# First attention: the output projection from bfloat16 parts instead of float32

### What does this kernel compute?

```python
v = einsum('nlhd,ed->nlhe', ctx, Wv); k = einsum('nlhd,ed->nlhe', ctx, Wk)   # 77 keys, 16 heads of 32
q = einsum('nlhd,ed->nlhe', layernorm(x), Wq)
energy = where(mask == 0, -1e20, einsum('nqhd,nkhd->nhqk', q, k))
attention = softmax(energy / sqrt(512), axis=3)
out = einsum('nhql,nlhd->nqhd', attention, v).reshape(n, q_len, 512)
x = x + (out @ Wo.T + bo)                  # the product that the change rewrites
```

### What does the change do?

The weights wo are split once into a high and a low bfloat16 part, the high one by ScalarE ahead of its first exponential, the low one by GpSimd after tile 0. For every tile GpSimd splits the mixed rows in the same way in two operations on 128x512. The output product of a tile is then twelve bfloat16 matmuls (for each of four chunks high x high, high x low, low x high) in place of four float32 ones, which the profile shows as eight records.

`PRODUCTS` holds the three pairs of parts that other products of this kernel use already.

```diff
+        wo_parts = sb("wo_parts", [P, 2, CH, D], BF16)
+        mixed_parts = sb("mixed_parts", [P, 2, 2, CH, P], BF16)
...
         @block.gpsimd
         def _(pool):
+            def split_mixed(t):
+                pool.wait_ge(unit_copied, unit["mix", t] + 1)
+                if t >= 2:
+                    pool.wait_ge(out_ready, t - 1)
+                parts = mixed_parts[:, t % 2, :, :, :]
+                nc.gpsimd.tensor_copy(parts[:, 0, :, :], mixed_t[:, t % 2, :, :]).then_inc(mixed_high, 1)
+                pool.wait_ge(mixed_high, t + 1)
+                nc.gpsimd.tensor_tensor(parts[:, 1, :, :], mixed_t[:, t % 2, :, :], parts[:, 0, :, :], ALU.subtract
+                                        ).then_inc(mixed_low, 1)
+
             pool.wait_ge(bo_in, 16)
             for t in range(NT):
+                if t >= 2:
+                    split_mixed(t - 2)
                 for half in range(2):
...
                 nc.gpsimd.tensor_tensor(core.x[:, t, :], core.x[:, t, :], bo[:, :], ALU.add).then_inc(bo_added, 1)
+                if t == 0:
+                    pool.wait_ge(wo_high, 1)
+                    nc.gpsimd.tensor_tensor(wo_parts[:, 1, :, :], wo[:, :, :], wo_parts[:, 0, :, :], ALU.subtract
+                                            ).then_inc(wo_low, 1)
+            for t in range(NT - 2, NT):
+                split_mixed(t)
...
             def output(t):
-                pe.wait_ge(unit_copied, unit["mix", t] + 1)
+                pe.wait_ge(mixed_low, t + 1)
                 if t >= 1:
                     pe.wait_ge(out_added, t)
                 for c in range(CH):
-                    last = nc.tensor.matmul(out[:, :], mixed_t[:, t % 2, c, :], wo[:, c, :],
-                                            start=(c == 0), stop=(c == CH - 1))
+                    for a, d in PRODUCTS:
+                        last = nc.tensor.matmul(out[:, :], mixed_parts[:, t % 2, a, c, :], wo_parts[:, d, c, :],
+                                                start=(c == 0 and a == d == 0),
+                                                stop=(c == CH - 1 and (a, d) == PRODUCTS[-1]))
                 last.then_inc(out_ready, 1)
...
                 if step == 3:
-                    pe.wait_ge(weights_in, 16)
+                    pe.wait_ge(wo_low, 1)
...
                 act.wait_ge(unit_ready, u + 1)
                 if t >= 2:
-                    act.wait_ge(out_ready, t - 1)
+                    act.wait_ge(mixed_low, t - 1)
                 nc.scalar.activation(mixed_t[:, t % 2, :, :], bank(u)[:, :].rearrange("p (c n) -> p c n", c=CH),
                                      ACT.Copy).then_inc(unit_copied, 1)
...
             turned(0)
+            act.wait_ge(weights_in, 16)
+            nc.scalar.activation(wo_parts[:, 0, :, :], wo[:, :, :], ACT.Copy).then_inc(wo_high, 1)
             for step in range(NT + 2):
```

More of the change, by code:

```diff
@@ L364, in attention0 @@
         probs_ready = sem("probs_ready"); unit_ready = sem("unit_ready"); unit_copied = sem("unit_copied")
+        wo_high = sem("wo_high"); wo_low = sem("wo_low"); mixed_high = sem("mixed_high"); mixed_low = sem("mixed_low")
         out_ready = sem("out_ready"); out_added = sem("out_added"); stats_made = sem("stats_made")
```

### Where does the old version spend its time?

One profiled execution on the slowest core, in us unless ns is written; L12 is line 12 of the kernel. 1 busy time (PEld: TensorE's weight loads), 2 busy tenths in 40 slices (PEclk: granted clock), 3 DMA queues, 4 the chain that ended last, 5 costly groups with the idle time before them and its releaser, 6 DMA issues.

```text
span 2696.4 us, 43468 instructions
## 1 busy us (share of the span) xinstructions
PE 2290.3 (85%) x14611; PEld 1165.8 (43%) x14791; DVE 1539.0 (57%) x2416; ACT 1026.8 (38%) x1628; POOL 1204.0 (45%) x1011
## 2 busy tenths in 40 slices
PE   8799984666666579999996599999999999999990
PEld 5466652232322235555553244444444444444440
DVE  4589978888888657777788622232323322332226
ACT  2365647887888554555554111111111111111110
POOL 0334432776788723455557650060534602361205
PEclk9799996888898779999998799999999999999995
DMA  6400005333344844455455463263545534554537
GB/s 242 148 1 2 2 3 190 129 129 129 144 180 183 316 91 79 77 127 121 108 123 146 133 149 74 62 159 74 132 113 144 156 66 103 126 144 117 129 66 273
DMA packets 475064, 329.56 MB, mean 122 GB/s; under 512 B 382362, under 2 KB 385434, under 8 KB 474426
## 3 DMA queue, kind: packets, MB, share of 16 engines
q1 hardware_dynamic: 451898, 248.15, 34.9%
q0 software_dynamic: 23040, 79.72, 9.3%
HBM read 101.77 MB, written 136.64 MB: 88 GB/s over the span
## 4 chain that ended last, share of the span: by engine, by line
PE 52%; DVE 6%; issue 3%; DMA 2%; ACT 2%; POOL 1%; SPq 0%; POOLq 0%; ACTq 0%; DVEq 0%
PE e_gate_up L2202 27%; PE e_out L2215 14%; PE a_ring L989 5%; PE a_out L1035 4%; DVE a_run L1342 1%; DVE weights L1242 1%; DVE a_top L1249 1%; PE a_ring L945 1%; PE a_ring L1023 1%; DVE a_total L1262 0%; ACT a_xn L1087 0%; DMA e_mid<-sorted_y,plan_y_rows 0%; PE a_scores L1006 0%; ACT weights L1115 0%; DMA e_mid_t<-e_mid_parts 0%
## 5 line engine op out<-in xcount | busy, mean ns | idle before, releaser
L2202 PE MATMUL e_gate_up<-weights,keys 128*128 x3337 | 745.1, 380 | 16.8 <-DMA keys<-sorted_x 13.1
L2266 DVE TENSOR_TENSOR e_mid<-e_gate,e_gate_up 128x512 f32<-128x512 f32 x142 | 97.6, 687 | 763.2 <-ACT e_gate L2241 763.2
L2202 PEld LDWEIGHTS e_gate_up<-weights,keys 128*128 128x128 bf16 x3408 | 334.0, 98 | 416.2 <-issue 15.4
L2215 PE MATMUL e_out<-weights,e_mid_t 128*128 x1668 | 379.2, 380 | 7.1 <-issue 2.6
L2241 ACT ACTIVATE e_gate<-e_gate_up 128x512 f32<-128x512 f32 x142 | 84.8, 597 | 639.3 <-PE e_gate_up L2202 639.3
L2215 PEld LDWEIGHTS e_out<-weights,e_mid_t 128*128 128x128 bf16 x1704 | 167.1, 98 | 208.4 <-issue 10.2
L2100 POOL TENSOR_TENSOR e_token<-e_token 1x1 f32<-1x1 f32 x6 | 1.1, 184 | 507.1 <-PE e_out L2215 507.1
L1657 PE MATMUL f_out<-f_w,hidden 128*128 128x512 f16 x512 | 144.3, 409 | 96.9 <-ACT hidden L1776 96.8
L1588 POOL TENSOR_TENSOR f_shared<-f_shared 128x512 f32<-128x512 f32 x128 | 187.5, 1468 | 76.8 <-DVE f_shared L1889 76.8
L1577 POOL TENSOR_TENSOR hidden<-hidden,f_up_row 128x512 f32<-128x512 f32 x128 | 185.3, 1461 | 78.0 <-ACT f_up_row L1808 78.0
L2107 POOL TENSOR_TENSOR weights<-raw_weights,weights 128x1024 bf16<-128x1024 f32 x88 | 189.5, 2154 | 7.4
(11 more groups left out here) (297 smaller groups left out, 3746.1 us busy)
## 6 DMA issues: line engine op xcount, KB each, us to landing
sorted_x<-f_zero_row SPq DMA_DIRECT2D x8, 8448.0 KB, 24.1
raw_weights<-in_w POOLq DMA_DIRECT2D x88, 512.0 KB, 4.2
sorted_y<-f_zero_row SPq DMA_DIRECT2D x1, 18176.0 KB, 72.0
sorted_y<-e_y_rows SPq DMA_DIRECT2D x71, 256.0 KB, 2.2
x<-in_x SPq DMA_DIRECT2D x4, 2048.0 KB, 21.2
out<-x SPq DMA_DIRECT2D x32, 256.0 KB, 5.2
hidden<-in_w_t SPq DMA_DIRECT2D x1, 4096.0 KB, 17.6
f_shared<-in_w_t SPq DMA_DIRECT2D x1, 4096.0 KB, 13.4
```

The source lines that it names most:

```text
L2202: last = nc.tensor.matmul(gate_up[half][:, part, :], x_t[:, u, a, k, :], plan.weights13[:, bass.ds(expert % 2, 1), b, k, col:col + 512], s ...
L2215: last = nc.tensor.matmul(out[:, :], mid_t[:, u, j // (MC // 2), a, j % (MC // 2), :], plan.weights2[:, bass.ds(expert % 2, 1), b, j, :], ...
```

### How long did it take before?

| what | value |
|---|---|
| time, median of 3 | 2688.98 us (2685.16 to 2691.02) |
| the profiled execution | 2698.39 us, span 2696.4 us |
| TensorE busy, whole span | 2290.3 us (85%) |
| VectorE, ScalarE, GpSimd busy, whole span | 57%, 38%, 45% |
| TensorE, VectorE, ScalarE, GpSimd busy in 200 to 270 us (first attention) | 69.20, 63.30, 42.06, 29.12 of 70.00 us |
| granted TensorE clock in 200 to 270 us | 1.00 |
| the weights wo, from issue to landing | 7.2 us |
| ScalarE, copy of 128x4096 float32 to 16 bits (L1735) | 3.60 us |
| ScalarE, load of the table ahead of the first exponential (L506) | 1.28 us |
| GpSimd, add of bo to 128x512 float32 (L409) | 1.27 us |

### What did the forecast say?

A loop through three engines, without the output product, was taken to set the 8.64 us step; +4.8 at the start, -2.4 in the drain, -1 for an early step and about 0 in steady steps gave +1.4: 2690.5 us, between 2681 and 2697.

### Did it help?

About level: a run takes 0.23% more time than it did.

| | median | range |
|---|---|---|
| before | 2688.98 us | 2684.65 to 2693.43 |
| after | 2694.44 us | 2691.24 to 2705.75 |

The ratio is 1.0023, with a 95% interval of 1.0016 to 1.0030: 4.3 to 8.1 us slower. (The profiled spans, 2696.4 us before and 2690.8 after, stand the other way round. Behind the first attention, in stages that the change does not touch, the two executions differ by 9.8 us.

A forecast was written before the change was run, and what follows sets the result against it.

The forecast's parts named there:

- no change as the likeliest case: Whole kernel: a time the same as before was given 0.72, faster 0.13, slower 0.15.
- In steady steps about 0 of it reaches the end: Steady steps of 8.64 us: TensorE only waits longer at the fourth flip, so about 0 of its saving reaches the end.
- The products that are cheaper by 27 us: Output product on TensorE: 3.64 us a tile becomes 2.79, 27 us less over 32 tiles.
- The first exponential moves by 4.8 us: Start of the stage: ScalarE waits for wo, copies it, loads its table; first exponential from 110.26 to about 115, +4.8 us.
- The 1.8 us forecast for the copy: Start, ScalarE: the copy of wo, 128x2048, takes some 1.8 us, half of the 3.60 for 128x4096.
- the sum: First exponential +4.8 us, drain about -2.4, one early step -1, steady steps about 0: +1.4 us in all.
- GpSimd's work per tile: GpSimd's split, two operations near 1.3 us, fits in its idle time, a step ahead of the product.
- The clock: Steady steps, strongest way to slower: longer waits lower the granted clock, most steps 1.3 us longer, to 2720; slower got 0.15.
- The early step: Outside the steady steps: one early step that the products bound gives -1 us.
- the drain: End of the stage: three shorter products follow each other, the last split hides behind the product before, about -2.4 us.

### Why was the prediction right about the step and missed part of what the start costs?

The forecast was 2690.5 us with no change as the likeliest case; it came out at 2694.44, inside the range of 2681 to 2697, but slower by 0.23% (0.16 to 0.30).

- **Main cause of the outcome.** The change takes some 25 us of work from TensorE, which did not hold the steps, and puts the split of the weights on the path at the start, where it is paid in full: 4.38 us to the second tile's scores and 1.91 to the third's. With the high part split later and the low part left out, these scores came as early as before, the stage took 296.90 us against 297.09, and the kernel 2688.09 us, level with the 2688.35 of the kernel before in the same session (ratio 1.0001, 0.9992 to 1.0010).
- **"In steady steps about 0 of it reaches the end": right.** The step was 8.64 us before and after. The loop of scores, shifts, exponential, normalization, copy of the first flip, fourth flip and next scores held it, and TensorE's saving turned into a wait of 0.95 us a step at the fourth flip. With only the normalization moved out of that loop, in ScalarE's list, most steps of the changed kernel fell to 7.94 us and the time to 2673.43 us.
- **"The products that are cheaper by 27 us": right in size.** Twelve bfloat16 matmuls took 2.86 us a tile where 2.79 was forecast, against 3.64.
- **"The first exponential moves by 4.8 us": right, 4.4.** The copy of wo started at its landing (111.31), took 1.91 us, and the table load of 1.28 followed it. Tile 1's scores came 4.38 us later behind those of tile 0. The 1.8 us forecast for the copy was half of a row of 3.60 us that the table ahead of the prediction calls a copy to 16 bits; the trace and the kernel have there an absolute value that stays in float32, so that the sizes agree is in part luck.
- **The step that failed: the sum has no term for GpSimd's subtraction of the weights.** The prediction weighed GpSimd's work per tile alone, and asked of it only whether it fits in GpSimd's idle time. The one instruction of 4.62 us that makes the low part fits there too, but it held VectorE's subtraction of the maximum for 3.01 us instead of 0.80, inside the loop. Without that instruction VectorE's took 0.80 us again, and tile 2's scores followed tile 1's in 10.43 us instead of 12.65: 2.2 us. The kernel then took 2690.9 us.
- **The clock: named as the way to slower, and put at nothing in the sum.** The forecast gave this mechanism most steps and 1.3 us each. The trace of the changed kernel shows two of 26 steps of 9.22 us at a granted clock of 0.82 and 0.81, +0.58 us each, and a third drop near the end of the stage, where a product took 4.32 us instead of 2.76. That is some 2.7 us, as much as the subtraction. The kernel before, with TensorE busy 99% of the stretch, shows none.
- **The early step and the drain: -1 and -2.4 forecast, -1.4 and -1.8 measured.** Both are near for reasons that the forecast did not have. In the early step the granted clock was 0.83 before and 1.00 after; where a run without the low part had 0.81 there, the step took 9.22 us against 10.07 before, a gain of 0.85. In the drain the third drop took 1.6 us back; in that same run, which had no drop there, the last two stretches gained 3.4 us.

The stage's account in the traces is +4.29 us (forecast +1.4), and the medians differ by 5.46, with an interval of 4.3 to 8.1. Whether the rest is noise or the number of clock drops, which differed between the traces, was not tried. Why the clock fell in some steps and not in others that look the same stays open as well.

### What carries over to other kernels?

An engine that is busy 99% of a stage need not be what holds it: follow one step round from a repeating instruction to itself, and if the sum of the waits and durations is the period without the engine's big item in it, shortening that item buys only idle time until the loop is shorter too. What is then worth moving is whatever stands in the loop without belonging to it; here one normalization, moved by a few places in a list, brought 21 us on top of the change. In the kernel before the same move brought only 6 us, because TensorE's own work, 8.44 us a step, stood right below the 8.64 of the loop. Work that is done once is put where its engine waits anyway and its input has landed, and on GpSimd it is set against what VectorE does at the same time.

### What did the runs show of the hardware?

In these traces VectorE and GpSimd hold each other up for nearly all that is left of the other's instruction, in either direction, and the profile counts the wait as part of the held instruction. In the kernel after, VectorE's `a_e<-a_e,a_top` (both inputs in SBUF) took 3.01 us and ended 0.67 us after GpSimd's 4.62 us subtraction, while the add with the scores in PSUM and the reduction beside it kept to 0.78 and 0.80. With GpSimd's subtraction left out it took 0.80. In the kernel before, GpSimd's add of bo is the one held, 1.85 us against its usual 1.27, after it started 0.08 us behind VectorE; the timeline:

```profile
115.97 0.80 DVE L565 TENSOR_TENSOR a_e<-a_e,a_top 128x616 f32<-128x616 f32 x1
116.05 1.85 POOL L409 TENSOR_TENSOR x<-x,a_bo 128x512 f32<-128x512 f32 x1
```

The Trainium skill, "SBUF — State Buffer", section "Who interferes with whom", says that a VectorE instruction with two SBUF inputs contends with a GpSimd instruction that reads SBUF; its section "Summary: rules for kernel authors" says that the second of the two to issue fully blocks until the first finishes. These traces agree on who is held: 3.01 us in place of 0.80 where GpSimd came first, 1.85 in place of 1.27 where VectorE did. The block is not quite full here: the first left 2.34 us of its run and the second was 2.21 longer, and 0.72 and 0.58 in the other case.

The granted clock of TensorE fell in two of the 26 steps of the changed kernel from tile 4 to tile 30, to 0.82 and 0.81. In the step ahead of each TensorE had waited 0.95 of 8.64 us for the copy of a flip, as it did in the steps that kept 1.00. With the normalization moved behind the copies of the flips, where these waits were 0.24 to 0.41 us a step, 100 us of steps had 1.00, and so had the kernel before, with TensorE busy 232.37 of 235 us.
